# First convolution unit of the mamba layer placed ahead of the last down products of the shared expert; root and w_out split moved

## What was changed

On PE, `xbc(0, 0)` is issued before `down(NC - 1)`, and the wait for all additions of the shared expert stands behind that. Unit n of the convolution takes bank 7 - n % 2 in place of 6 + n % 2, so that the first one writes bank 7, which `down` does not use. The wait for `s_sh` goes. ACT takes the root of the norm after unit 10 of the shared expert in place of unit 9, and DVE scales the rows of that norm before the product of unit 11. The scaling and the high split of `w_out` on ACT stand behind `raw(0, 1)`, the low split on DVE behind the third tap of the first unit, and ACT waits for it behind `raw(0, 4)`, ahead of the first `silu` that overwrites the staging buffer.

```diff
--- before.py
+++ after.py
@@ -416,10 +416,8 @@
         back_bank = lambda c, i: banks[2 + (5 * c + i) % 2]
         SCAN_PEEL = 3 * NB
 
-        def mamba_pe(pe):
+        def mamba_pe(pe, last_shared):
             mm, tr = nc.tensor.matmul, nc.tensor.transpose
-            pe.wait_ge(s_sadd, NT)
-            pe.wait_ge(s_sh, 3 * NC)
             wait_split(pe, W_OUT - 1)
 
             def xbc(c, q):
@@ -427,7 +425,7 @@
                 need(pe, s_xin, n - 1)
                 w = slice(DI + m * P, DI + (m + 1) * P)
                 for k in range(KT):
-                    last = mm3(banks[6 + n % 2][:], wih[:, k, w], wil[:, k, w], xTh[:, c, k, :], xTl[:, c, k, :], k == 0, k == KT - 1)
+                    last = mm3(banks[7 - n % 2][:], wih[:, k, w], wil[:, k, w], xTh[:, c, k, :], xTl[:, c, k, :], k == 0, k == KT - 1)
                 last.then_inc(s_xbc, 1)
 
             def rows_of(c, i, bank, w):
@@ -468,6 +466,9 @@
             for c in range(NC):
                 pe.wait_ge(s_xTl, KT * (2 * NC + c + 1))
                 xbc(c, 0)
+                if c == 0:
+                    last_shared()
+                    pe.wait_ge(s_sadd, NT)
                 xbc(c, 1)
                 if c:
                     b_back(c - 1)
@@ -572,9 +573,9 @@
                 n, m = CONV_TILES * c + q, CONV_ORDER[q]
                 act.wait_ge(s_xbc, n + 1)
                 need(act, s_conv, TAPS * (n - 2))
-                a(xin[n % 3][:, TAPS:], banks[6 + n % 2][:], ACT.Copy)
+                a(xin[n % 3][:, TAPS:], banks[7 - n % 2][:], ACT.Copy)
                 need(act, s_silu, n - 2)
-                a(cv[n % 3][:], banks[6 + n % 2][:], ACT.Identity, bias=cb[:, m:m + 1], scale=cw[:, m, TAPS:CONV]).then_inc(s_xin, 1)
+                a(cv[n % 3][:], banks[7 - n % 2][:], ACT.Identity, bias=cb[:, m:m + 1], scale=cw[:, m, TAPS:CONV]).then_inc(s_xin, 1)
 
             def silu(c, q):
                 n, m = CONV_TILES * c + q, CONV_ORDER[q]
@@ -600,12 +601,13 @@
                 act.wait_ge(s_xtr, t + 1)
                 a(xs[:, t].rearrange("p h d -> p (h d)"), back_bank(c, 1 + i)[:], ACT.Copy).then_inc(s_xs, 1)
 
-            wait_split(act, W_OUT)
             for c in range(NC):
                 raw(c, 0)
                 if c:
                     silu(c - 1, CONV_TILES - 1)
                 raw(c, 1)
+                if c == 0:
+                    split_high(act, W_OUT)
                 if c:
                     b_rows(c - 1)
                     x_rows(c - 1, 0)
@@ -621,6 +623,8 @@
                 if c + 1 < NC:
                     norm_sqrt(act, 2 * NC + c + 1)
                 raw(c, 4)
+                if c == 0:
+                    wait_split(act, W_OUT)
                 silu(c, 2)
                 z_silu(c, 0)
                 raw(c, 5)
@@ -786,6 +790,8 @@
                             v.tensor_copy(halo[:, m, :], xin[q % 3][:, CH:]).then_inc(s_saved, 1)
                         if c + 1 < NC:
                             next_norm(2 * NC + c + 1, q * TAPS + k)
+                        if c + q == 0 and k == TAPS - 1:
+                            split_low(dve, v, W_OUT)
                     if q == 2:
                         dve.wait_ge(s_dt, c + 1)
                         v.tensor_tensor(dts[:, 0, c * TPC:(c + 1) * TPC, :], dt_bank(c)[:, 0:TPC * NH].rearrange("p (t h) -> p t h", h=NH),
@@ -1275,7 +1281,7 @@
                         rows_by_lane()
                     if n in (5, 6):
                         split_high(act, LOADS_B + n - 5)
-                    if n == 9:
+                    if n == 10:
                         norm_sqrt(act, 2 * NC)
                 if end == NC:
                     norm_high(act, 2 * NC)
@@ -1341,7 +1347,6 @@
             if upto < 3:
                 return
 
-            split_high(act, LOADS_C - 1)
             mamba_act(act)
             if upto < 4:
                 return
@@ -1608,6 +1613,8 @@
             def shared(first, end):
                 mult(3 * first)
                 for n in range(3 * first + 1, 3 * end):
+                    if n == 11:
+                        norm_scale(dve, 2 * NC)
                     mult(n)
                     if n % 3 == 1 and n // 3 > first:
                         add_shared(n // 3 - 1)
@@ -1621,12 +1628,9 @@
                     if n == 9:
                         dve.wait_ge(s_comb, TPC)
                         norm_moments(dve, 2 * NC)
-                    if n == 10:
-                        norm_scale(dve, 2 * NC)
                 dve_rest(dve, 2 * NC)
                 low(3 * end - 1)
                 add_shared(NC - 1)
-                split_low(dve, v, LOADS_C - 1)
 
 
             def rows_low(j, u):
@@ -1861,10 +1865,9 @@
             for n in range(3 * SHARED_FIRST, 3 * NC):
                 shared(n, SHARED_FIRST)
             pe_norm(pe, 2 * NC)
-            down(NC - 1)
             if upto < 3:
                 return
-            mamba_pe(pe)
+            mamba_pe(pe, lambda: down(NC - 1))
             if upto < 4:
                 return
             mlp_pe(pe)
```

## The program it belongs to

```python
# end of layer 0: routed experts plus a shared expert
y = jnp.einsum('te,teh->th', cw, expert_out).reshape(b, s, h)
y = y + _swiglu_mlp(x, sw_gate, sw_up, sw_down).reshape(b, s, h)
# start of layer 1: projection, causal convolution of width 4, gate, SSD, output projection
zxbcdt = hidden_states @ W_in
z = zxbcdt[..., :D_INNER]
xbc = zxbcdt[..., D_INNER:D_INNER + CONV_DIM]
dt = zxbcdt[..., D_INNER + CONV_DIM:]
xbc = causal_conv1d(xbc, conv_w, conv_b)
...
y = ssd_chunked(x, dt, A, Bs, Cs, D).reshape(b, l, D_INNER)
y = gated_rmsnorm(y, z, norm_w)
return y @ W_out
```

## The kernel as it stood

| | |
|---|---|
| median of 3 runs | 702.33 us (701.91 to 702.37) |
| profiled execution, its own time | 699.69 us |
| span of its core | 697.7 us |
| PE busy | 563.2 us (81%) |
| DVE busy | 473.0 us (68%) |
| ACT busy | 291.4 us (42%) |
| POOL busy | 232.1 us (33%) |
| last shared-expert units and first convolution unit | about 250 to 283 us |

### Profiler output for the unedited kernel

The page is one execution under the profiler, slowest core; times in us unless marked ns, Lnnn a source line. Parts: engine busy times, 40 slices in busy tenths (PEclk is TensorE's granted clock), DMA queues, the critical chain, the costliest instruction groups (busy, mean ns, idle before and its releaser), DMA issues. The chain is left out here.

```text
span 697.7 us, 9749 instructions
## 1 busy us (share of the span) xinstructions
PE 563.2 (81%) x3095; PEld 450.4 (65%) x3096; DVE 473.0 (68%) x934; ACT 291.4 (42%) x634; POOL 232.1 (33%) x182
## 2 busy tenths in 40 slices
PE   2721766999999987888976799999961798999997
PEld 1720345788887866666764366777640576989897
DVE  6999988544443555987866699999969744534341
ACT  2542341444544434577666244444441243323220
POOL 1075104433330540531000888888639100000000
PEclk9965787999999999899999899999985699999999
DMA  8200600333332310211001000000110000000001
GB/s 317 78 1 30 175 1 30 107 92 104 99 96 96 131 54 8 61 31 31 1 0 45 16 0 2 0 0 0 60 60 0 1 0 1 1 31 0 31 1 61
DMA packets 22640, 32.39 MB, mean 46 GB/s; under 512 B 3856, under 2 KB 18672, under 8 KB 22608
## 3 DMA queue, kind: packets, MB, share of 16 engines
q1 hardware_dynamic: 13584, 17.55, 7.5%
q0 software_dynamic: 3408, 9.31, 4.8%
q10 hardware_dynamic: 5616, 5.11, 2.1%
HBM read 22.66 MB, written 9.31 MB: 46 GB/s over the span
## 5 line engine op out<-in xcount | busy, mean ns | idle before, releaser
L1133 POOL DMA_INDIRECT gx<-normed_rows,row_i x39 | 39.4, 1010 | 95.3 <-PE bank L1799 52.4
L1687 PE MATMUL bank<-K,xhat 128*128 128x128 f32 x128 | 25.1, 334 | 54.9 <-DVE xhat L1377 54.9
L397 PE MATMUL bank<-xTh,w1h 128*128 128x512 f32 x128 | 53.5, 418 | 15.6 <-DVE xTl L1399 15.6
L1141 POOL DMA_INDIRECT xs<-slots_out,slot_i x32 | 36.9, 1152 | 74.1 <-DVE X L729 43.2
L994 DVE TENSOR_TENSOR h_act<-h_act,bank 128x512 f32<-128x512 f32 x32 | 22.0, 688 | 54.3 <-ACT h_act L954 54.3
L1687 PEld LDWEIGHTS bank<-K,xhat 128*128 128x128 f32 x128 | 18.2, 164 | 61.7 <-issue 52.9
L703 POOL TENSOR_TENSOR R<-K,dts 128x1024 f32<-128x1024 f32 x16 | 31.2, 1947 | 67.5 <-DVE dts L819 67.5
L954 ACT ACTIVATE h_act<-bank 128x512 f32<-128x512 f32 x32 | 19.1, 598 | 78.8 <-PE bank L399 78.8
L398 PE MATMUL bank<-xTl,w1h 128*128 128x512 f32 x128 | 51.8, 404 | 0.0
L399 PE MATMUL bank<-xTh,w1l 128*128 128x512 f32 x128 | 51.5, 402 | 0.0
L752 DVE SCALAR_TENSOR_TENSOR cv<-xin,cw,cv 128x512 f32<-128x512 f32 x48 | 35.6, 744 | 15.0 <-ACT cv L577 14.9
(11 more groups left out here) (281 smaller groups left out, 1840.3 us busy)
## 6 DMA issues: line engine op xcount, KB each, us to landing
slots_out<-yo ACTq DMA_DIRECT2D x39, 128.0 KB, 1.7
gul<-in_w_gu_t SPq DMA_DIRECT2D x4, 704.0 KB, 9.3
X<-in_x SPq DMA_DIRECT2D x4, 512.0 KB, 5.8
normed_rows<-xhat SPq DMA_DIRECT2D x4, 512.0 KB, 3.6
stage<-in_w_t SPq DMA_DIRECT2D x4, 512.0 KB, 3.4
out<-X SPq DMA_DIRECT2D x4, 512.0 KB, 2.9
stage<-in_w_in SPq DMA_DIRECT2D x2, 644.0 KB, 5.4
d1l<-in_w_down_t SPq DMA_DIRECT2D x2, 512.0 KB, 6.0
```

The lines of the kernel that those rows point to most:

```text
L397: nc.tensor.matmul(o, ah, bh, start=first, stop=False)
L1133: g.indirect_dma_start(gx[j % 4][:], None, xn_dram, bass.IndirectOffsetOnAxis(row_i[:, j:j + 1], 0)).then_inc(s_gx[j % 4], 16)
L1141: g.indirect_dma_start(got[t % 4][:, k, :], None, ys_dram, bass.IndirectOffsetOnAxis(slot_i[:, k, t:t + 1], 0)).then_inc(s_got[t % 4], 16)
L1687: last = nc.tensor.transpose(norm_bank(n, k)[:, i * P:(i + 1) * P], xhat[:, c * TPC + i, k * P:(k + 1) * P], ident)
```

## Timing with the edit

New time over old: 0.9932, so faster.

| | before | with the change |
|---|---|---|
| median | 702.35 us (701.91 to 702.42, 4 executions) | 697.45 us (697.06 to 697.95, 4 executions) |
| ratio | | 0.9932, 95% interval 0.9915 to 0.9949 |
| span of the profiled execution | 697.7 us | 695.5 us |

The medians differ by 4.9 us, the two spans by 2.2 us.

What follows compares the result with a forecast made beforehand. VectorE was taken as full from about 278 us, so its earlier taps count. Root and order gains, less table loads and moved w_out work, left 2.4 us at unit 1's first tap: 699.9 us, range 697.9 to 702.0.

Steps and rivals of the forecast that it cites:

- the size of the sum: At the seam between shared expert and first convolution units: first tap of unit 1 at 280.3 us, not 282.66; 2.4 us left.
- The root: ScalarE's root moved behind the silu of unit 10: 2 us gained, up to 1.5 us more by clock, about 1 us back.
- The clock as an extra that might come: TensorE's clock, which fell behind the 2.60 us idle time in the third down, might stay up: up to 1.5 us more.
- The table loads: On ScalarE, the root's two table loads now stand ahead of the silu of unit 11 and give back about 1 us.
- The first tap 4.97 us earlier: On VectorE, root and order together bring the first tap near 273.3 us in place of 278.27 us.
- Order and w_out as parts that add to the root: Convolution unit fills TensorE idle time, taps start after the last addition; w_out's 1.70, 1.06, 1.23 us move between first and second unit.
- The way to the other side: VectorE idle through ScalarE's w_out work, last down products delayed by as much as they gained; with another clock fall 703.8 us.
- VectorE carries the gain on: Behind the seam, VectorE, full from about 278 us, carries on the 2.4 us gained at unit 1's first tap.
- The range: Whole kernel: 697.9 to 702.0 us around 699.9; chances 0.68 faster by over 0.2%, 0.25 within 0.2%, 0.07 slower.

## Afterwards

### Why the prediction missed

The main cause of the gain is the place of one ScalarE instruction, the square root of the next layer's norm with its table loads. Before, it stood after unit 9 of the shared expert and ahead of the silu of unit 10. That silu then ran at 256.16 us, 4.1 us after its products had ended: 2.6 us of it ScalarE waited for the variance from VectorE, and 1.5 us were the root and the second table load. VectorE's additions, which free TensorE's banks in the third down (the down products of the third chunk of tokens), came late with it. With the root after unit 10 TensorE's wait there fell from 2.60 to 0.30 us. With the root put back and all else kept the kernel took 701.01 us, ratio 1.0009 (0.9987 to 1.003), so no gain was left that could be measured. With the root alone moved it took 698.94 us, ratio 0.9974 (0.9958 to 0.999), and the change with all its parts 0.9932 and, timed again, 0.9934.

The step that failed is the size of the sum. It put the whole change at 2.4 us, all of it at the seam. At the seam the traces show 3.0 us, and the term that was too small is the root's. The medians differ by 4.9 us, and for what lies between 3.0 and 4.9 us the prediction had no term; its cause stays open.

Point by point, with the places at the seam counted from the third down's first product:

- *The root: 2 us for the wait, up to 1.5 us for the clock, about 1 us given back.* The mechanism held and the size was too small. The wait was worth 2.28 us and the clock 1.49 us, and the two loads ahead of the last silu cost 0.75 us: 3.02 us net, where the three terms with the whole of the clock make 2.5 us. That accounts for most of the 0.6 us by which the sum missed the seam. The prediction does not say how much of the clock its 2.4 us hold.
- *The clock as an extra that might come.* It came whole. Before, the clock fell behind the idle 2.6 us and the last two tiles of the third down took 3.75 us; in the change it stayed at 1.00 in the granted-clock column and they took 2.26 us. The Trainium skill, TensorE: Matmul & The Clock Gate, section Terms, takes the price of a throttled stretch as its length times the share of the clock that is withheld. A mean clock of 0.79 over 8 us is 3.4 us at half clock, for which an estimate by that page is 1.7 us; the instructions' starts show 1.49 us.
- *The table loads.* Each took 1.28 us, and the pair with the root between them 2.81 us, from 259.95 us to the next silu at 262.76 us. The Trainium skill, ScalarE: Activation LUTs, section What ACT_TABLE_LOAD costs, has about 1283 ns for the load, and with that the trace agrees, and 1380 ns of drain on top, which this trace does not show: from the start of one load to the start of the next it is 1.52 us, with the root's 0.20 us in between.
- *The first tap 4.97 us earlier, and the w_out work taking back about 2.6 us before the second unit.* The first tap came 5.42 us earlier and 2.42 us were taken back, though the three pieces of w_out work add to 3.99 us. VectorE waits 1.20 us for ScalarE's high split and then splits for 1.23 us. The direction and the size held.
- *Order and w_out as parts that add to the root.* Not as put. Without the root they gave nothing: the convolution unit ahead of the last down costs 0.88 us up to the last addition, the first tap gains 3.28 us behind that, and the w_out work takes back 2.42 us, so that the second unit's first tap stood at 29.85 us, against 29.80 us before. With the root alone moved, that first stretch is longer in the old order too, 8.95 us in place of 8.02 us, as the last down then runs at half clock for most of its length; of the root's 3.05 us 2.13 us were left, at 27.67 us. So order and w_out cost nothing more there, and with all parts the tap came at 26.80 us, 0.87 us earlier than with the root alone. Neither part does it alone: with the root and the convolution unit ahead, but w_out in its old place, it came at 27.68 us, and with root and w_out but the old order at 28.48 us.
- *The way to the other side: VectorE idle through the w_out work, the last down delayed by the convolution unit, another clock fall.* In part it came. VectorE idled 1.20 us of the w_out work, and the clock did fall behind TensorE's wait of 2.04 us for the norm, to 0.61 from 267 to 271 us. But it fell in the kernel before too, to 0.67 there, and the last down began 14.09 us behind the third in place of 15.49 us.
- *VectorE carries the gain on.* In one trace of two. From the third down to the end of the span it was 444.8 and 444.5 us in two traces of before and 441.4 us in the first of the change. In the second of the change it was 443.8 us, with the clock at 0.56 in a stretch where it was 1.00 in the first. That this clock is the reason is likely, but no run tests it.
- *The range, 697.9 to 702.0 us.* It was laid around 702.33 us and a sum. The kernel before had 701.78 us as the median of 31 executions and 701.17 us of 19 others, and single ones lay from 696.85 to 704.15 us. The three times given were a narrow sample, and a range of 2 us below the sum left no room for it together with a mis-sized term.

What stays open: the traces place 3.0 us at the seam and, to the end of the span, 3.4 us in the first pair but less than 1 us in the second. The medians say 4.9 us, with an interval from 3.6 to 6.0 us, and 4.7 us, with one from 3.0 to 6.2 us; over all executions timed they are 701.2 us (64) and 697.0 us (12), which is 4.2 us. Whether more than the seam's gain is there, for instance in how often the clock falls later on, can't be told from two traces of each kernel.

### What to carry to other kernels

A small instruction of another function on ScalarE holds up what stands behind it in program order by its wait for the operand and by the table load that leads back; the load ahead of it can run under that wait. Here this was 4.1 us on the silu that TensorE's banks hung on, and 0.75 us one unit later, when the operand was there: put such an instruction behind the product that the busy engine waits for, not ahead of it. Price an idle time of TensorE together with the products behind it at half clock; here 2.28 us of wait took 1.49 us of clock with it. Work moved into the stretch before a full engine is not removed: an earlier first tap counted only as far as the second unit's came earlier too. And before a sum of 2 us is compared with medians, the scatter of the kernel has to be known from more than three executions.

### What the runs showed of the hardware

From the third down to the second unit's first tap the two traces of the kernel before agree to 0.02 us and the two of the change to 0.2 us, while whole executions of the kernel before scattered from 696.85 to 704.15 us. One thing that differs between traces is where the granted clock falls. From 222 to 230 us it was 0.79 in the first trace of the change and 1.00 in the second, with the same instructions in the same order, and the third down began 31.58 us behind VectorE's split of the last expert's hidden rows in the first and 29.99 us behind it in the second. The two executions of the change, 222 to 230 us; the columns are us, busy time (instructions) of PE, PEld, DVE, ACT and POOL, PE clock, DMA share and GB/s:

```profile
222.00:230.00 8.00, 6.93 (x25) 5.31 (x26) 0.47 (x2) 1.75 (x4) 0.00 (x0) 0.79 0.66 215
```

```profile
222.00:230.00 8.00, 6.93 (x32) 5.46 (x32) 1.11 (x2) 1.75 (x4) 0.00 (x0) 1.00 0.64 215
```

In all eight traces of this case, two of the kernel before, two of the change and four with a part of it, the same holds: in the five with a clock of 0.79 there the distance is 31.54 to 31.58 us, in the three with 1.00 it is 29.96 to 29.99 us. So one fall of the clock is worth 1.6 us there, about half of what the change brings, and it is there or not from one execution to the next.
